# The down projection of a gated FFN as seven half-size products, in a one-core kernel of two mixer layers

**Profiler page.** The page is one execution under the profiler, slowest core; times in us unless marked ns, Lnnn a source line. Parts: engine busy times, 40 slices in busy tenths (PEclk is TensorE's granted clock), DMA queues, the critical chain, the costliest instruction groups (busy, mean ns, idle before and its releaser), DMA issues.

```text
span 1436.1 us, 26662 instructions
## 1 busy us (share of the span) xinstructions
PE 1374.8 (96%) x10240; PEld 861.3 (60%) x10240; DVE 957.8 (67%) x1589; ACT 616.7 (43%) x1252; POOL 720.9 (50%) x598
## 2 busy tenths in 40 slices
PE   5999999999999999998889999999999999999889
PEld 2444447777777677765556565666666665665444
DVE  6798786565456455578678566666666666787684
ACT  5354544333233233243455554554545455545310
POOL 1355644342243233323567676767666666765440
PEclk9999999999999999999999999999999999999999
DMA  6233332111001001023466556556565656566622
GB/s 230 80 70 70 67 66 56 41 30 45 16 30 45 1 30 48 1 51 77 102 121 128 110 91 114 110 108 121 99 119 99 103 99 116 111 115 107 112 66 89
DMA packets 325867, 118.34 MB, mean 82 GB/s; under 512 B 314880, under 2 KB 314880, under 8 KB 325760
## 3 DMA queue, kind: packets, MB, share of 16 engines
q1 hardware_dynamic: 325760, 116.80, 39.6%
HBM read 34.97 MB, written 4.19 MB: 27 GB/s over the span
## 4 chain that ended last, share of the span: by engine, by line
PE 80%; DVE 9%; issue 3%; ACT 3%; POOL 2%; DMA 1%; SPq 1%; DVEq 0%; ACTq 0%; POOLq 0%
PE bank L424 26%; PE bank L425 26%; PE bank L426 26%; DVE sig_o L1295 1%; DMA stage<-w_in 1%; PE bank L596 1%; SPq L318 1%; DVE y_l L1192 1%; DVE u_l L1307 1%; DVE x L1261 1%; POOL p_hl L1863 1%; ACT y_h L840 1%; DVE w_l L1157 1%; ACT p_e L1046 1%; POOL sig_i L1767 1%
## 5 line engine op out<-in xcount | busy, mean ns | idle before, releaser
L424 PE MATMUL bank<-yT_h,w_h 128*128 128x512 f16 (+1 forms) x1040 | 343.1, 330 | 2.6 <-DVE xa L1671 1.5
L425 PE MATMUL bank<-yT_l,w_h 128*128 128x512 f16 (+1 forms) x1040 | 343.0, 330 | 0.0
L426 PE MATMUL bank<-yT_h,w_l 128*128 128x512 f16 (+1 forms) x1040 | 342.3, 329 | 0.0
L1863 POOL TENSOR_TENSOR p_hl<-p_e,p_hl 128x512 f16<-128x512 f32 (+1 forms) x128 | 177.2, 1406 | 160.3 <-ACT p_hl L1055 160.1
L1046 ACT ACTIVATE p_e<-bank,sneg 128x512 f32<-128x512 f32 (+3 forms) x256 | 131.2, 524 | 59.9 <-DVE sneg L1528 59.7
L1035 ACT ACTIVATE w_h<-r_cos 128x512 f16<-128x512 f32 (+1 forms) x80 | 50.4, 631 | 244.4 <-POOL r_cos L1843 244.4
L1261 DVE SCALAR_TENSOR_TENSOR x<-bank,x 128x512 f32<-128x512 f32 (+1 forms) x128 | 87.0, 687 | 100.4 <-PE bank L426 99.7
L426 PEld LDWEIGHTS bank<-yT_h,w_l 128*128 128x128 f16 x1040 | 102.5, 99 | 70.3 <-issue 3.9
L424 PEld LDWEIGHTS bank<-yT_h,w_h 128*128 128x128 f16 x1040 | 102.4, 98 | 65.7 <-issue 3.4
L425 PEld LDWEIGHTS bank<-yT_l,w_h 128*128 128x128 f16 x1040 | 102.4, 98 | 61.8 <-issue 2.8
L1849 POOL TENSOR_TENSOR w_l<-r_cos,w_h 128x512 f16<-128x512 f32 (+1 forms) x80 | 92.5, 1156 | 52.3 <-ACT w_h L1035 52.3
(11 more groups left out here) (171 smaller groups left out, 3405.9 us busy)
## 6 DMA issues: line engine op xcount, KB each, us to landing
stage<-w_in SPq DMA_DIRECT2D x20, 640.0 KB, 5.1
stage<-w_in SPq DMA_DIRECT2D x24, 512.0 KB, 3.7
stage<-w_in SPq DMA_DIRECT2D x5, 768.0 KB, 4.6
x<-x_in SPq DMA_DIRECT2D x3, 1024.0 KB, 9.0
out<-x SPq DMA_DIRECT2D x3, 1024.0 KB, 4.8
pT<-p_hl SPq DMA_TRANSPOSE x128, 3.7
x<-x_in SPq DMA_DIRECT2D x4, 256.0 KB, 3.7
aoT<-ao_hl SPq DMA_TRANSPOSE x64, 3.5
```

What stands on the lines that cost most here:

```text
L424: nc.tensor.matmul(dst, ah, bh, start=first, stop=False, skip_group_check=shared)
L425: nc.tensor.matmul(dst, ah, bl, start=False, stop=False, skip_group_check=shared)
L426: return nc.tensor.matmul(dst, al, bh, start=False, stop=last, skip_group_check=shared)
L1863: nc.gpsimd.tensor_tensor(pair[:, :, 1, :], p_e[:, e + lo:e + hi].rearrange("p (k c) -> p k c", c=P), pair[:, :, 0, :], ALU.subtract).then ...
```

**Old kernel.**

| what | value |
|---|---|
| time, median of 3 runs | 1430.34 us (1429.55 to 1430.74) |
| profiled execution | 1437.91 us, span 1436.1 us |
| granted TensorE clock, mean | 0.982 |
| PE (matmul) busy | 1374.8 us (96%) |
| VectorE (DVE) busy | 957.8 us (67%) |
| GpSimd (POOL) busy | 720.9 us (50%) |
| ScalarE (ACT) busy | 616.7 us (43%) |
| PE in the chain that ended last | 80% |

**Computes.**

```python
x = x + _L0_attn_ref(_layernorm(x), Wi, Wf, Wg, g_norm_weight, Wo)
x = x + _L0_ffn_ref(_layernorm(x), w_gate, w_up, w_down)
x = x + _L1_attn_ref(_layernorm(x), Wqkv, Wo)
x = x + _L1_ffn_ref(_layernorm(x), W, b, lora_A, lora_B, gate_w, gate_b)

def _L0_ffn_ref(x, w_gate, w_up, w_down):          # x (4, 512, 512), hidden size 2048
    gate = jnp.einsum('bsd,hd->bsh', x, w_gate)
    up = jnp.einsum('bsd,hd->bsh', x, w_up)
    gated = jax.nn.silu(gate) * up
    return jnp.einsum('bsh,dh->bsd', gated, w_down)
```

**Modification.** The down product goes by a Strassen scheme too, with 84 matmuls of 256 columns: seven products of the gated quarters (three as they are, four mixed: T_1 to T_4) and of mixed weight chunks. ScalarE makes seven high parts and VectorE seven low parts a step where there were four, GpSimd makes the four mixed gated quarters in place, ScalarE keeps one product, VectorE makes two sums, adds four results to x, and GpSimd adds the kept sums to x in three further adds (down_fixes). The down weights are packed like those of gate and up and mixed by GpSimd. The weight chunks are spread over other places of the steps: one at the beginning of a step, one late, behind the work that TensorE waits for; so are the mixed rows of the last sequence. In the last quarter the statistics of the attention's layer norm are taken a step later, behind the last add of a sequence (down_done). At the start of the attention GpSimd rotates and splits the first key and queries ahead of the last three adds, ScalarE's order follows that of VectorE shown below, a query projection of the first attention step is moved ahead of its last scores, and the keys have another place in the weight buffer.

```diff
 PRODUCTS = ((0, 1, 0), (3, 5, 1), (4, 4, 2), (5, 3, 3), (1, 2, 0), (6, 0, 1), (2, 6, 3))
+B11, B21, B22, T_1, T_3, T_2, T_4 = range(7)
+DOWN = ((0, B11, 0), (6, B22, 2), (3, T_1, 3), (5, T_3, 1), (1, B21, 0), (4, T_2, 2), (2, T_4, 1))
+LO_ORDER = {B11: 1, B22: 2, B21: 3, T_1: 4, T_3: 5, T_2: 6, T_4: 7}
...
                 i = 4 * q + r
                 if isinstance(i, int) and i == 0:
                     free = (((u_done, NC * B), (ms_out, B)),) + ((),) * 3
+                elif isinstance(i, int) and i == 1:
+                    free = tuple(((x_new, X_FFN - NT + k + 1),) for k in range(4))
                 else:
-                    free = tuple(((x_new, X_FFN + NT * (i - 2) + k + 1),) for k in range(4))
+                    free = (((x_new, X_FFN + NT * (i - 2) + 3),), ((x_new, X_FFN + NT * (i - 2) + 4),),
+                            ((down_sum, 2 * (i - 2) + 1),), ((down_sum, 2 * (i - 2) + 2),))
                 if isinstance(q, int) and q == 0:
                     pe.wait_ge(fy_flipped, 128 * (r + 1))
                 pe.wait_ge(w_lo, FIRST_FFN + 6 * q + 2)
...
             def down(q, r):
                 i = 4 * q + r
+                X, z = X_FFN + NT * i, FFN_BANKS[r % 2]
                 pe.wait_ge(w_lo, FIRST_FFN + 6 * q + 6)
-                pe.wait_ge(gated_lo, 4 * i + 4)
-                for t in range(NT):
-                    pe.wait_ge(up_sum, 5 * i + (3, 4, 4, 5)[t])
-                    back(FFN_BANKS[r % 2][t], t, gated_h, gated_l, ring(3 * q + 2), (0, 1, 2, 3), True, True,
-                         lambda c: (c // 2 * 2 + t // 2) * QUARTER + c % 2 * HALF - t // 2 * HALF).then_inc(out_ready, 1)
+                begun = {0: (up_sum, 5 * i + 3), 1: (up_sum, 5 * i + 4), 2: (up_sum, 5 * i + 1), 3: (up_sum, 5 * i + 5)}
+                again = {0: (down_kept, i + 1), 1: (x_new, X + 2), 2: (x_new, X + 1)}
+                for n, (j, g, k) in enumerate(DOWN):
+                    pe.wait_ge(gated_lo, 7 * i + LO_ORDER[g])
+                    first = k in begun
+                    pe.wait_ge(*(begun.pop(k) if first else again[k]))
+                    fresh, ends = first or k == 2, k >= 2 or not first
+                    for m in range(2):
+                        for c in range(2):
+                            wo, go = ring(3 * q + 2) + c * U_PART + j * HALF, g * QUARTER + c * HALF + m * P
+                            last = mm3(bank[z[k]][:, m * HALF:(m + 1) * HALF], cols(gated_h, go, P), cols(gated_l, go, P),
+                                       cols(w_h, wo, HALF), cols(w_l, wo, HALF), fresh and m == 0 and c == 0, ends and m == 1 and c == 1, True)
+                    last.then_inc(down_ready if n in (0, 2, 5) else out_ready, 1)
             def ffn_quarter(q):
                 for r in range(B):
...
                 if prev:
                     att_back(it - 1, 0)
                     att_back(it - 1, 1)
+                if not prev:
+                    pe.wait_ge(rp_read, T + 3)
+                    query(it + 1, 1, 1)
                 scores(it, 3)
                 if prev:
                     att_back(it - 1, 2)
                 weigh_v(it, 1)
-                if following:
+                if prev and following:
                     pe.wait_ge(rp_read, T + 3)
                     query(it + 1, 1, 1)
                 if prev:
...
+            def keep_down(q, r):
+                i = 4 * q + r
+                act.wait_ge(down_ready, 3 * i + 1)
+                need(act, down_fix, 3 * i)
+                nc.scalar.activation(down_t[:, 0:QUARTER], bank[FFN_BANKS[r % 2][0]][:, :], ACT.Copy, scale=1.0 / (S_G * S_W)).then_inc(down_kept, 1)
...
+            def down_add(q, r, k, out_half, row_half, count):
+                i = 4 * q + r
+                dve.wait_ge(out_ready, X_FFN + NT * i + count)
+                need(dve, down_fix, 3 * (i - 3))
+                xq = x_quarter(r, out_half, row_half)
+                nc.vector.scalar_tensor_tensor(out=xq, in0=pairs(bank[FFN_BANKS[r % 2][k]][:, :]), scalar=1.0 / (S_G * S_W), in1=xq,
+                                               op0=ALU.mult, op1=ALU.add).then_inc(x_new, 1)
+            def down_sums(q, r):
+                i, z = 4 * q + r, FFN_BANKS[r % 2]
+                t1, t3 = down_t[:, 0:QUARTER], down_t[:, QUARTER:2 * QUARTER]
+                dve.wait_ge(down_ready, 3 * i + 3)
+                dve.wait_ge(down_kept, i + 1)
+                nc.vector.scalar_tensor_tensor(out=t1, in0=bank[z[2]][:, :], scalar=1.0 / (S_G * S_W), in1=t1, op0=ALU.mult, op1=ALU.add).then_inc(down_sum, 1)
+                dve.wait_ge(down_sum, 2 * i + 1)
+                need(dve, down_fix, 3 * i)
+                nc.vector.scalar_tensor_tensor(out=t3, in0=bank[z[3]][:, :], scalar=1.0 / (S_G * S_W), in1=t1, op0=ALU.mult, op1=ALU.add).then_inc(down_sum, 1)
...
                     begin = q_is(q, 0) and r == 0
                     if begin:
                         fy_lo_rows(B - 1, 0)
-                    else:
+                    if not more:
                         weights_early(q, r)
                     up_sums(q, r)
+                    lo(q, r, B11)
+                    if more:
+                        weights_early(q, r)
+                    if q_is(q, 0) and r == 1:
+                        fy_lo_rows(B - 1, 1)
+                    if final and r:
+                        down_done(r - 1)
+                        ln_stats(N_ATT + r - 1, r - 1)
+                    lo(q, r, B22)
+                    if more:
+                        gate_sums(nq, nr, (0,))
+                    lo(q, r, B21)
+                    if more:
+                        gate_sums(nq, nr, (1,))
+                    lo(q, r, T_1)
+                    lo(q, r, T_3)
+                    if more:
+                        gate_sums(nq, nr, (2,))
+                    else:
+                        rotate(0, 0, 5)
+                    lo(q, r, T_2)
+                    if more:
+                        gate_sums(nq, nr, (3,))
+                    else:
+                        rotate(1, 1, 6)
+                    lo(q, r, T_4)
+                    if not more:
+                        rotate(2, 0, 7)
+                    down_add(q, r, 2, 0, 1, 1)
+                    down_add(q, r, 1, 1, 1, 3)
+                    weights_late(q, r)
+                    down_add(q, r, 0, 0, 0, 2)
+                    down_sums(q, r)
+                    down_add(q, r, 1, 1, 0, 4)
+                    if final and r:
+                        ln_lo_part(N_ATT + r - 1, r - 1)
                     if q_is(q, 0) and r < 2:
                         fy_lo_mixed(B - 1, r)
-                    lo(q, r, 0)
-                    lo(q, r, 3)
-                    if more:
-                        gate_sums(nq, nr, (0,))
-                    lo(q, r, 1)
-                    if more:
-                        gate_sums(nq, nr, (1,))
-                    lo(q, r, 2)
-                    if more:
-                        gate_sums(nq, nr, (2, 3))
-                    else:
-                        rotate(0, 0, 5)
-                        rotate(1, 1, 6)
-                        rotate(2, 0, 7)
-                    if begin:
-                        fy_lo_rows(B - 1, 1)
-                    if r:
-                        weights(q, (0, 0, 1, 3)[r])
-                    if final and r:
-                        ln_lo_part(N_ATT + r - 1, r - 1)
-                    update_x(X_FFN + NT * i, r, FFN_BANKS[r % 2], lambda t: 1.0 / (S_G * S_W), N_ATT + r if final else None, r < B - 1)
+            def down_done(r):
+                wait_alone(down_fix, 3 * (4 * (NQ - 1) + r + 1), 0)
...
                     update_end(X, last_b, norm)
             def att_begin():
-                update_end(X_ATT - NT, B - 1, N_ATT + B - 1)
+                down_done(B - 1)
+                ln_stats(N_ATT + B - 1, B - 1)
                 next_chunk(-1)
             def att_end(ln, norm):
...
                     pool.wait_ge(up_sum, 5 * (4 * q + r) + count)
                     nc.gpsimd.tensor_tensor(at, at, by, ALU.mult).then_inc(up_fix, 1)
+                def down_fixes(r):
+                    i = 4 * q + r
+                    t1, t3 = down_t[:, 0:QUARTER], down_t[:, QUARTER:2 * QUARTER]
+                    pool.wait_ge(down_sum, 2 * i + 2)
+                    for out_half, row_half, t, count in ((0, 1, t3, 1), (1, 1, t3, 2), (1, 0, t1, 4)):
+                        xq = x_quarter(r, out_half, row_half)
+                        pool.wait_ge(x_new, X_FFN + NT * i + count)
+                        nc.gpsimd.tensor_tensor(xq, xq, pairs(t), ALU.add).then_inc(down_fix, 1)
                 for r in range(B):
                     i = 4 * q + r
                     if q_is(q, 0) and r == 0:
-                        fy_mix_rows(B - 1, 0)
+                        mix_weights(FIRST_FFN + 5)
                     u2 = kept[:, r % 2 * 2 * QUARTER:(r % 2 * 2 + 1) * QUARTER]
```

(140 more changed lines are left out.)

17 lines of the change are left out of this document (7 added, 10 removed).

**Outcome.** Slower: a run takes 1.8% more time than it did.

The change makes the kernel slower: 1455.32 us (1452.83 to 1461.02) against 1430.03 us (medians of four runs each), ratio 1.0182 with a 95% interval of 1.0162 to 1.0202. The profiled execution after took 1452.8 us, with a span of 1451.0 us at a mean granted clock of 0.985; VectorE is busy for 1068.0 us (957.8 before) and GpSimd for 921.8 us (720.9). The profiled execution before was 7.9 us slower than that kernel's median (its FFN began at 211.2 us, after the change at 203.2 us), so the two spans are not set against each other here, only the FFN.

A forecast was written before the change was run, and what follows sets the result against it. In the FFN only the length of TensorE's matmul stream was taken to count: 1430.3 us less 19 for shorter down products, plus 1 lost at the attention's start, gives 1412 us, between 1405 and 1421.

The forecast's parts named there:

- The shorter stream: Down products in the FFN: 10.4 us a step becomes 9.2, saving 1.2 us a step and 19 us over 16 steps.
- Both still fit: FFN step of about 27.5 us: VectorE's some 20 us and GpSimd's some 19 us of work fit beside TensorE's stream.
- The tight place inside down: Down's last product waits for an add to x that can start only after the fifth product, 1.3 us earlier.
- VectorE and GpSimd slowing each other: Contrary case: wait inside down or late T_4 holds TensorE 2 us a step, about 1444 us; chance of slower 0.09.
- The start of the attention: Last adds, followed by four statistics blocks on VectorE, come later; the moved query fills some idle time; 1 us lost.

**Why the prediction was wrong.**

**The main cause.** The change made the kernel 25.3 us slower (1455.3 against 1430.0 us) because VectorE no longer reads the gate's bank in time: the bank holds the gate's fourth product, and the gate's seventh and last product goes into it again. In seven of the 16 steps VectorE must make the low part of a weight chunk (the early chunk, which the change put behind the step's first low part) between up's last product and the gate's last product, and beside GpSimd's product and new mixes that chunk takes 4.3 us instead of 2.2. TensorE waits 2.5 to 2.7 us each time, 18.7 us in all, which eats the 19.1 us that the shorter down product gives. With the low parts of these chunks left out the kernel took 1435.0 us, and those seven waits were gone. The other losses are 9.9 us in the last quarter, 6.8 us in its last down product, 6.0 us in the first quarter and 4.9 us at a lower clock behind three of the waits; 2.4 us were gained at the start of the attention.

**The shorter stream: right.** The prediction took 84 matmuls of 256 columns at 0.109 us against 48 of 512 at 0.216, 1.2 us a step and 19 us in all. After the change a down product took 9.2 us, and with the low parts of the early chunks and the last quarter's layer norm left out TensorE was busy for 300 of 300 us between 300 and 600 us, with 918 recorded matmuls in each 100 us.

**"Both still fit": the step that failed.** The prediction added the new work of VectorE (some 20 us) and GpSimd (some 19 us) to their busy time and set the sums against a step of 27.5 us. The sums were even low: after the change VectorE was busy for 72.6 and GpSimd for 77.8 of 100 us, some 21 and 22 us of a step (100 us held 880 matmuls, and a step has 252). For GpSimd the prediction had no term for mixing the down weights: between 300 and 600 us weight mixing went from 2.9 to 5.3 us a step, and the four new mixes took 6.8 us where the prediction took 5.1. But a full step is not the limit. The limit is the stretch between two events of TensorE, the end of up and the start of the gate's last product. In one of the seven steps VectorE finishes up's last sum at 430.56 us, and the gate's last product could have started near 437.5 us (its start at 440.25 less the wait), so VectorE has 7 us for whatever its queue holds up to that sum. It held 9.6 us: three low parts, 4.5 us with their slowing, the chunk, 4.3 us, and two sums, less some overlap of records. In a step without an early chunk the same sum was done 1.1 us before it was needed (408.9 against 410.0 us), and VectorE had stood idle for 1.2 us on the way. VectorE's timeline there:

```profile
404.88 1.74 DVE L1505 TENSOR_TENSOR gated_l<-gated,gated_h 128x512 f16<-128x512 f32 x1 [1.17 <-ACT gated_h L1007]
...
408.22 0.68 DVE L1476 TENSOR_TENSOR gated<-bank,kept 128x512 f32<-128x512 f32 x1
```

The chunk's 4.3 us less these 2.3 us, and 0.9 us more for the three low parts (4.5 against 3.6 us), make 2.9 us; 2.7 us were measured. The Trainium skill, page "TensorE: Matmul & The Clock Gate", in its opening table, gives VectorE's queue as strictly first in, first out; the trace agrees, for the sum at 439.51 us had its bank full since about 435 us and still ran behind the chunk and two low parts.

**The tight place inside down: the wrong one.** The prediction saw the narrowest margin between the add to x and down's last product. There VectorE had been at rest for 1.3 to 3.2 us when the bank came, in all 16 steps, and 13 of the 16 down products ran without any wait. One of these adds in VectorE's timeline:

```profile
390.57 0.69 DVE L1514 SCALAR_TENSOR_TENSOR x<-bank,x 128x512 f32<-128x512 f32 x1 [2.94 <-PE bank L440]
```

What it overlooked was the gate, which overlaps with the down product's preparation and reuses a bank for its own last product.

**VectorE and GpSimd slowing each other: right as a danger, put in the wrong place and given too small a chance.** The prediction's contrary case was 2 us a step inside down, or a late last mix, and 1444 us. The slowing is there: the chunk's two operations took 0.95 and 1.22 us with GpSimd at rest and 2.02 and 2.29 us beside its product and mixes, and the mean low part of the middle of the kernel went from 978 to 1155 ns. The Trainium skill, page "SBUF — State Buffer", says in its section "Who interferes with whom" that a VectorE instruction with both inputs in SBUF contends with a GpSimd instruction that reads SBUF, and in its section "Summary: rules for kernel authors" that the second of the two to issue is blocked until the first finishes. The trace agrees on both points: beside the mixes a low part took up to 1.75 us, while the sums with one input in a bank stayed at 0.68 us; and with the chunk's low part cut to 16 columns its operation still took 1.24 us and ended with GpSimd's product (426.69 and 426.66 us). With GpSimd's four mixes cut to 16 columns and the chunk left in its place the kernel took 1428.5 us and waited 0.5 us in all for that sum. So two things together make the wait, the chunk in the queue and GpSimd's mixes beside it; taking away either ends it.

**Is it the new place of the chunk?** Only in part. With the chunk put back at the step's start the kernel took 1448.9 us, 6.4 us less: in six steps waits of 1.1 or 1.4 us then stood before up's last product. With the gate's first two sums taken ahead of the second and third low parts instead, and everything computed, the seven waits were gone and it took 1446.9 us: VectorE's order is part of the cause, and mending it alone gives 8.5 us of the 25 back.

**The start of the attention: sized wrongly.** The prediction took 1 us of loss there. From the last down's end to the projections behind the second head's scores 2.4 us were gained (19.8 us after, 22.2 us before). The loss lay ahead of it, in the last quarter, which the prediction passed over: statistics and normalized rows of the layer norm, now taken a step later, stand in the same queues. These waits made 9.9 us and stayed at 9.9 us with the early chunks' low parts alone left out; with the layer norm cut to 16 columns too they fell to 2.3 us, and the kernel took 1426.6 us, 8.4 us less and 0.3% faster than before the change. And the last down product waits 6.8 us for ScalarE, whose copy of the bank stands behind two high parts of the rotated key and query, which wait for GpSimd. TensorE's and ScalarE's timelines there:

```profile
691.85 0.37 PE L438 MATMUL bank<-w_h,gated_h 128*128 128x256 f16 x1 [6.65 <-ACT down_t L1013]
```

```profile
686.96 0.63 ACT L1089 ACTIVATE w_h<-r_cos 128x512 f16<-128x512 f32 x1 [2.09 <-POOL r_cos L1970]
690.59 0.63 ACT L1089 ACTIVATE w_h<-r_cos 128x512 f16<-128x512 f32 x1 [3.00 <-POOL r_cos L1970]
691.12 0.58 ACT L1013 ACTIVATE down_t<-bank 128x512 f32<-128x512 f32 x1
```

**What stays open.** How much of the seven waits the slowing alone is worth was not measured: cutting GpSimd's mixes also shortens GpSimd's own chain. The waits of the last down product and of the first quarter, and the clock's part, are read from the trace; no run was aimed at them.

**What to carry to other kernels.**

An engine with free time in a step can still stop the one that has none: list what its queue holds between the event that lets it begin and the event that waits for it, and set that sum, not the busy share, against the distance of the two events. A bank that a later product of the same group reuses is such an event, and so each read of it belongs ahead of work that nobody waits for yet. When work moves to GpSimd, price VectorE's operations with two SBUF operands at their time beside a busy GpSimd, here 1.7 times the time alone for a low part (1155 ns on average against 680 ns) and twice for the early chunk.

**What the runs showed of the hardware.**

VectorE, on two SBUF operands, and GpSimd took turns by whole operations. In one of the seven steps with a wait GpSimd's product ended at 433.00 us, VectorE's 128x768 operation at 433.82, GpSimd's first mix at 434.94, VectorE's 128x1024 operation at 436.03 and GpSimd's second mix at 437.15 us: each ended 0.8 to 1.1 us behind the other engine's last, which is near its time alone (0.95, 1.26, 1.22 and 1.26 us), though each had started when its own engine came free. So both sides lose: GpSimd's mixes of 512 columns rose from 1.26 us to 1.98 and 2.25 us. With the chunk's low part cut to 16 columns VectorE's operation took 1.24 us, and in all seven steps it ended within 0.05 us of GpSimd's product of 512 columns (1.72 us): the short operation was held until the long one was done.

Three waits also cost clock. Windows of the changed kernel just behind two of them (busy us and count of each engine, granted clock, DMA share, GB/s):

```profile
470.40:473.00 2.60, 2.53 (x12) 1.79 (x13) 2.60 (x4) 0.63 (x1) 2.51 (x2) 0.50 0.03 6
...
691.80:695.00 3.20, 3.15 (x16) 2.19 (x16) 0.76 (x2) 1.06 (x1) 1.94 (x2) 0.50 0.02 5
```

The granted clock there is 0.50, the lower of TensorE's two levels (1.2 GHz), and it was back at 1.00 by 475 us; with a third stretch behind the wait at 285 us (0.63 between 285 and 288 us) this came to 4.9 us. Other waits of the same 2.7 us, that at 440.25 us for one, were followed by a clock of 1.00.
